# Mixing layer: the combined matrix applied before the decayed scores instead of after them, and net back moved by one unit

## What was changed

`mix_values` now multiplies the transposed r by `wc` and stands right behind the scores in unit 0; ScalarE copies the result to `vv` in that unit. `mix_out`, now in unit 1, multiplies the decayed scores, as weights, by `vv`, which gives the sum in token layout in bank b2. `net_back` stands at the end of unit 1 instead of unit 0, `net_high` goes from unit 0 to unit 1 and `net_low` from unit 1 to unit 2. The waits follow. The renamed tile and semaphores are left out of the diff.

```diff
@@ -518,13 +518,13 @@
                     return
                 silu_pair(i, 2 * q + 1)
                 high(i, 2 * q + 1)
-                if q == 0 and mixes(i - 2):
-                    net_high(i - 2)
                 if q == 0 and i:
                     take_ffn(i)
-                if q == 1 and mixes(i - 1):
-                    act.wait_ge(zd_done, i - 1)
-                    nc.scalar.copy(zd[:], b2[:]).then_inc(zd_ready, 1)
+                if q == 0 and mixes(i - 1):
+                    act.wait_ge(vv_done, i - 1)
+                    nc.scalar.copy(vv[:].rearrange("p n d -> p (n d)"), b1[:]).then_inc(vv_ready, 1)
+                if q == 1 and mixes(i - 2):
+                    net_high(i - 2)
                 if q == 2 and mixes(i):
                     normalise(0, r, xm, r_ready, i)
                 if q == 3 and mixes(i):
@@ -769,7 +769,7 @@
                         dve.wait_ge(mix_done, i - 1)
                         dve.wait_ge(xr_ready, i - 1)
                         wait(dve, xs_ready, i - 2)
-                        nc.vector.tensor_tensor(xn[:], b1[:].rearrange("p (n d) -> p n d", d=D), xr[:],
+                        nc.vector.tensor_tensor(xn[:], b2[:].rearrange("p (n d) -> p n d", d=D), xr[:],
                                                 ALU.add).then_inc(xn_ready, 1)
                         statistics(1, xn, xn_ready, i - 1)
                     leaves(i, q)
@@ -783,7 +783,7 @@
                     for b, bank in enumerate((b2, b0)):
                         dve.wait_ge(s_done, BPG * (i - 2) + b + 1)
                         nc.vector.tensor_tensor(pt[:, b, :], bank[:, 0:MW], mask[:], ALU.mult).then_inc(pt_ready, 1)
-                if q == 1 and mixes(i - 2):
+                if q == 2 and mixes(i - 2):
                     net_low(i - 2)
                 if q == 1 and mixes(i):
                     wait(dve, xr_ready, i - 1)
@@ -1017,13 +1017,15 @@
             def mix_turn(i):
 
                 pe.wait_ge(r_ready, i)
-                wait(pe, xn_ready, i - 1)
+                if mixes(i - 2):
+                    pe.wait_ge(ffn_in_ready, GROUPS + i - 2)
                 transposes(b1, r, rd_done)
 
             def mix_scores(i):
 
                 pe.wait_ge(rd_ready, i)
                 pe.wait_ge(ffn_in_ready, GROUPS)
+                wait(pe, xn_ready, i - 1)
                 for b, bank in enumerate((b2, b0)):
                     nc.tensor.matmul(bank[:, 0:T], rd[:, b, 0:P], rd[:, b, 1:1 + T], start=True, stop=True)
                     nc.tensor.matmul(bank[:, T:MW], rd[:, b, P:2 * P], rd[:, b, 1 + P:1 + T],
@@ -1031,27 +1033,28 @@
 
             def mix_values(i):
 
+                for j in range(TILES):
+                    b, u = divmod(j, UT)
+                    last = nc.tensor.matmul(b1[:, j * D:(j + 1) * D], rd[:, b, 1 + u * P:1 + (u + 1) * P], wc[:],
+                                            start=True, stop=True)
+                last.then_inc(vv_done, 1)
+
+            def mix_out(i):
+
+                pe.wait_ge(vv_ready, i)
                 for b in range(BPG):
                     pe.wait_ge(pt_ready, BPG * i - BPG + b + 1)
-                    nc.tensor.matmul(b2[:, b * T:(b + 1) * T], r[:, b * UT, :], pt[:, b, 0:T], start=True, stop=False)
-                    last = nc.tensor.matmul(b2[:, b * T + P:(b + 1) * T], r[:, b * UT + 1, :], pt[:, b, T:MW],
+                    nc.tensor.matmul(b2[:, b * T:b * T + P], pt[:, b, 0:P], vv[:, b * UT, :], start=True, stop=True)
+                    nc.tensor.matmul(b2[:, b * T + P:(b + 1) * T], pt[:, b, P:T], vv[:, b * UT, :],
+                                     start=True, stop=False)
+                    last = nc.tensor.matmul(b2[:, b * T + P:(b + 1) * T], pt[:, b, T:MW], vv[:, b * UT + 1, :],
                                             start=False, stop=True)
-                last.then_inc(zd_done, 1)
-
-            def mix_out(i):
-
-                pe.wait_ge(zd_ready, i)
-                if mixes(i - 1):
-                    pe.wait_ge(ffn_in_ready, GROUPS + i - 1)
-                for j in range(TILES):
-                    last = nc.tensor.matmul(b1[:, j * D:(j + 1) * D], zd[:, j * P:(j + 1) * P], wc[:],
-                                            start=True, stop=True)
                 last.then_inc(mix_done, 1)
 
             def net_back(i):
 
                 pe.wait_ge(ln2_ready, i)
-                pe.wait_ge(rd_ready, min(i + 1, GROUPS))
+                pe.wait_ge(vv_ready, min(i + 1, GROUPS))
                 transposes(b1, ln2, fd_done)
 
             def unit(i, q):
@@ -1071,7 +1074,7 @@
                 if n == 0:
                     return
                 if q == 1 and mixes(i - 1):
-                    mix_values(i - 1)
+                    mix_out(i - 1)
                 if q == 1 and i:
                     if i == 1:
 
@@ -1086,8 +1089,7 @@
                 outputs(before, (2 * q - 2) % STEPS)
                 if q == 0 and mixes(i - 1):
                     mix_scores(i - 1)
-                if q == 2 and mixes(i - 1):
-                    mix_out(i - 1)
+                    mix_values(i - 1)
                 if q == 3 and mixes(i):
                     mix_turn(i)
                 if n == 4:
```

More of the change, by code:

```diff
@@ L140, in hybrid_kernel @@
         pt = sb("pt", [P, BPG, MW])
-        zd = sb("zd", [P, GT])
+        vv = sb("vv", [P, TILES, D])
         xr = sb("xr", [P, TILES, D])
@@ L235, in hybrid_kernel @@
         pt_ready = sem("pt_ready")
-        zd_done = sem("zd_done")
-        zd_ready = sem("zd_ready")
+        vv_done = sem("vv_done")
+        vv_ready = sem("vv_ready")
         mix_done = sem("mix_done")
```

## The program it belongs to

```python
r = layernorm(x)
v = r @ W_write.T
wk = r shifted by one token            # key of token s is r[s - 1]
S[t, s] = r[t] . wk[s]                 # scores
M[t, s] = gamma ** (t - 1 - s) if t > s else 0
reads = (S * M) @ v
x = x + r + alpha * (reads @ W_read.T) # the layer returns r + ..., and x is the residual
```

```python
logits = x @ W_in.T + b_in
# each tree is walked by the signs of its logits; silu of the nodes on the walk, zero elsewhere
out = masked @ W_out.T
```

## Baseline

| what | value |
|---|---|
| median time | 252.3 us |
| profiled execution, its own time | 251.84 us |
| span of the profiled execution | 250.0 us |
| TensorE matmuls busy | 243.2 us, 97% |
| VectorE busy | 202.8 us, 81% |
| ScalarE busy | 187.0 us, 75% |
| GpSimd busy | 185.7 us, 74% |

### Profiler output for the unedited kernel

How to read it: one execution, slowest core, us unless ns; L and a number is a source line. 1 busy time by engine, 2 the same in 40 slices (tenths; PEclk the granted TensorE clock), 3 DMA queues, 4 the chain that set the end, 5 groups by cost and what they waited for, 6 DMA issues and landing times.

```text
span 250.0 us, 3518 instructions
## 1 busy us (share of the span) xinstructions
PE 243.2 (97%) x1168; PEld 193.5 (77%) x1184; DVE 202.8 (81%) x431; ACT 187.0 (75%) x275; POOL 185.7 (74%) x143
## 2 busy tenths in 40 slices
PE   8999999899999999999999999999999999999994
PEld 3689887687878787878878787878888677777772
DVE  3999789997979695979969695979769795868793
ACT  2488778889889766869946995869944995778671
POOL 2452466998989897779969799679949787778760
PEclk9999999999999999999999999999999999999999
DMA  6900000000000000000000000000000001000101
GB/s 214 427 22 3 1 0 3 0 0 1 4 0 0 0 3 0 0 0 4 1 0 0 0 3 0 0 0 3 14 29 3 0 0 43 0 3 0 42 0 42
DMA packets 5202, 5.40 MB, mean 22 GB/s; under 512 B 385, under 2 KB 4673, under 8 KB 4929
## 3 DMA queue, kind: packets, MB, share of 16 engines
q1 hardware_dynamic: 4672, 4.78, 5.3%
q10 hardware_dynamic: 512, 0.40, 0.5%
HBM read 4.14 MB, written 1.05 MB: 21 GB/s over the span
## 4 chain that ended last, share of the span: by engine, by line
PE 83%; DVE 9%; POOL 2%; issue 2%; ACT 1%; another core or an unknown queue 1%; DVEq 0%
PE ps L977 32%; PE ps L940 10%; PE ps L942 10%; PE ps L941 10%; PE ps L834 4%; PE ps L874 3%; PE ps L891 3%; DVE leaf_side L714 2%; DVE act_buf L696 2%; PE ps L973 2%; POOL al L337 2%; PE ps L906 1%; PE ps L851 1%; PE ps L861 1%; PE ps L1028 1%
## 5 line engine op out<-in xcount | busy, mean ns | idle before, releaser
L337 POOL TENSOR_TENSOR al<-act_buf,ah 128x1024 fp32r<-128x1024 f32 x62 | 147.8, 2407 | 34.4 <-ACT ah L480 34.4
L480 ACT CAST ah<-act_buf 128x1024 fp32r<-128x1024 f32 x62 | 65.2, 1051 | 1.9
L472 ACT ACTIVATE act_buf<-act_buf 128x1024 f32<-128x1024 f32 x47 | 49.7, 1058 | 19.5 <-DVE act_buf L696 19.5
L940 PE MATMUL ps<-xh,win_lo 128*128 128x512 f32 x128 | 54.7, 427 | 0.0
L977 PE MATMUL ps<-ah,wout_lo 128*128 128x512 f32 x128 | 52.2, 408 | 0.0
L942 PE MATMUL ps<-xh,win_hi 128*128 128x512 f32 x128 | 50.5, 395 | 0.0
L977 PE MATMUL ps<-ah,wout_hi 128*128 128x512 f32 x128 | 50.4, 394 | 0.0
L941 PE MATMUL ps<-xl,win_hi 128*128 128x512 f32 x128 | 50.4, 394 | 0.0
L714 DVE SCALAR_TENSOR_TENSOR leaf_side<-ps,nbias,side 128x512 bf16<-128x512 f32 x64 | 43.8, 742 | 0.0
L696 DVE SCALAR_TENSOR_TENSOR act_buf<-ps,col_sb,leaf_side 128x512 f32<-128x512 f32 x64 | 43.4, 741 | 0.0
L977 PE MATMUL ps<-al,wout_hi 128*128 128x512 f32 x128 | 40.6, 397 | 0.2 <-POOL al L337 0.2
(11 more groups left out here) (111 smaller groups left out, 305.9 us busy)
## 6 DMA issues: line engine op xcount, KB each, us to landing
xs<-in_x SPq DMA_DIRECT2D x4, 256.0 KB, 4.1
act_buf<-in_w_in SPq DMA_DIRECT2D x1, 1024.0 KB, 6.8
act_buf<-in_w_out SPq DMA_DIRECT2D x1, 1024.0 KB, 8.7
out_tokens<-xs SPq DMA_DIRECT2D x3, 256.0 KB, 2.2
bits<-in_bits_c SPq DMA_DIRECT2D x1, 576.0 KB, 9.7
sq_sb<-in_squares ACTq DMA_DIRECT2D x1, 256.0 KB, 3.9
out_tokens<-xs SPq DMA_DIRECT2D x2, 128.0 KB, 1.8
qk_sb<-in_q_k ACTq DMA_DIRECT2D x1, 64.0 KB, 3.2
```

The source lines that it names most:

```text
L337: nc.gpsimd.tensor_tensor(al[:, a, :, :], act_buf[:, a, :, :], ah[:, a, :, :].bitcast(F32), ALU.subtract).then_inc(low_ready, 1)
L472: nc.scalar.activation(act_buf[:, t % ABUF, :, :], act_buf[:, t % ABUF, :, :], ACT.Silu).then_inc(pair_acts, 1)
L480: nc.scalar.copy(ah[:, a, :, :], act_buf[:, a, :, :]).then_inc(high_ready, 1)
L940: nc.tensor.matmul(bank, lo, rhi, start=start, stop=False)
```

## A guess before measuring

The prediction took TensorE, busy for 97% of the span, as the bound. Its terms, -0.3 (own work) + 2.2 (leaf sides) + 0.9 (GpSimd in round 6), made +2.8 us: 255.1 us, range 253.5 to 256.2.

## On the chip

Slower: a run takes 1.5% more time than it did.

The changed kernel takes 255.95 us (median of 4 runs, 255.89 to 256.75), the kernel before 252.42 us beside it. The ratio is 1.0148, with a 95% interval of 1.0131 to 1.0165: 3.5 us slower. The profiled execution has a span of 254.1 us, against 250.0.

What follows compares the result with a forecast made beforehand.

Steps and rivals of the forecast that it cites:

- The two waits: TensorE waiting for VectorE's second pair of leaf sides in rounds 3 to 6, 2.2 us; for GpSimd in round 6, 0.9 us.
- the first: TensorE's own matmuls: at most 0.1 us saved in each of four groups, taken as -0.3 us.
- the second: Logits tile 3 of unit 3, rounds 3 to 6: TensorE waits 0.56 us each for leaf sides, +2.2 us.
- the third: Start of round 6: TensorE's 0.16 us wait for GpSimd's low part grows by 0.9 us.
- the copies on ScalarE: ScalarE's copies only change places, and vv is ready well before the output needs it; no cost.
- The second wait: Start of round 6, GpSimd's low part: VectorE's chain 0.68 us later, TensorE 0.24 earlier, 0.9 us more.

## Review

### Why the prediction was right, and which terms were off

The forecast was 255.1 us (253.5 to 256.2), slower; 255.95 us was measured, 3.5 us above the kernel before. The two waits were the right ones. Of the three terms of the sum (-0.3 + 2.2 + 0.9 = 2.8 us) the first had the wrong sign, the second was too small and the third a little too large, and the measured time lies 0.25 us below the top of the range. That the copies on ScalarE would cost nothing was right: TensorE has no wait for them in the changed kernel.

**The cause.** TensorE was the bound before, and in two places it now waits for another engine. The larger: VectorE's subtraction for the net's low part (net_low, 0.68 us) was moved between the two pairs of leaf sides in unit 2, while the product with the combined matrix left unit 2 of TensorE. TensorE then reaches logits tile 3 of unit 3 before the second pair of leaf sides is done and waits 0.62 us, in each of four rounds. With that subtraction alone moved behind the decision, where VectorE idles 0.88 us, the kernel took 253.77 us, 2.2 us less than the changed kernel, and TensorE's path lost 2.37 of its 3.77 us of growth. That is the main cause: about 2.4 of the 3.8 us.

**It takes both moves in rounds 3 to 5.** With an extra VectorE instruction of 0.68 us in that place, the kernel before took 253.26 us (252.27 without it): unit 3 grew by 0.00 us in rounds 3 to 5 and by 0.60 in round 6, where no product stood in unit 2. Where the product was put back into unit 2 of rounds 3 to 5 of the changed kernel, as useless work of 2.4 us, the time on TensorE rose by 0.34 us only (256.77 us against 255.95 for the kernel). The prediction said both: little slack left in rounds 3 to 5, and a small one to begin with in round 6.

**The size of that term was too small.** The prediction had 0.56 us a round, 2.2 us. It measured 0.62 us for the wait and 0.11 more as it ends (0.34 us instead of 0.23 to the next matmul); in round 6 that 0.11 stood there before the change too. Over the rounds 2 to 6 that is 2.85 us. Round 6 was taken to have 0.12 us of slack left like the others; it had none, and its unit 3 grew by 0.59 us. The subtraction was a little cheaper than assumed, as it set the leaf sides back by 0.60 us and not by 0.68. Two other things were missed, and they weighed more. The slack was read from the end of the leaf sides to the start of tile 3 as 0.92 us, with nothing for the signal between the engines; an extra VectorE instruction there that set them back by 2.09 us (258.97 us for the kernel) lengthened unit 3 by 1.32 in rounds 3 to 5, and with the 0.11 that leaves a slack of 0.88. And the product was taken at 0.80 us, the distance from its start to the next matmul, but the matmul behind it is followed at 0.32 us instead of 0.23: moving it moves 0.89 us. So TensorE comes to tile 3 with no slack even without the subtraction, which costs the 0.11 us at the end of a just-in-time wait in rounds 2 to 5 (unit 3 +0.12 us with the subtraction out of the way).

**The second wait was right, a little high.** At the start of round 6 TensorE waits for GpSimd's low part. The prediction had 0.9 us more; it measured 0.73: unit 0 grew by 0.37 us though the transposes of 0.36 us left it. (The reported wait grew from 0.16 to 0.69 us; the rest is the late start one output step before it.) Its reason there was both a later chain on VectorE, by 0.68 us, and an earlier TensorE, by 0.24. The runs show that either can make the wait alone. With the chain later and TensorE's work as before (the extra VectorE instruction of 0.68 us in the kernel before), unit 0 of round 6 grew by 0.59 us. With the chain at its old length (the subtraction behind the decision) the reported wait was still 0.69 us, and with the product then put back into unit 2 of round 5 it was 0.15 us, and the time did not rise (253.55 against 253.77 us). In the changed kernel the chain is 0.60 us later, and TensorE, held up by 0.72 us in unit 3 after losing the 0.89 of the product, only 0.17 earlier: 0.77 us, near the 0.73 measured.

**TensorE's own work did not shrink.** This step failed. The prediction took 0.3 us off, since six products of 128 columns at 0.20 us would replace 1.30 us of wider ones. (The saving was given as at most 0.10 us a group; four of them would be 0.4 and not 0.3.) The six take 0.22 us each, 1.34 us from the start of the first (150.72) to the start of the transposes behind them (152.06), where two of 256 and two of 128 columns took 1.30. Both forms have 768 columns, and they cost nearly the same. The 0.20 came from the 0.80 of the four, which leaves a part in the next distance. This term is +0.04 us in each of four rounds, +0.16 in all.

**The sum as measured**, on TensorE's path: 2.37 (the subtraction in front of the leaf sides) + 0.48 (0.12 of just-in-time starts in rounds 2 to 5) + 0.73 (GpSimd in round 6) + 0.16 (matmuls) = 3.74 us, and 3.77 were read from the first unit of round 2 to the last of round 7. The medians of the two kernels differ by 3.5 us.

### What to carry to other kernels

When one engine is the bound, read for each unit of work how much later than needed the other engines' results could arrive, and treat that slack as used by the work that stands in the unit: taking work out of a unit of the bounding engine spends its slack just as adding work to the other engine does. Before moving an instruction that nobody waits for soon, look for an idle stretch of its engine; here the same 0.68 us cost 2.4 us over four rounds in front of a result that was due, and nothing in a stretch of 0.88 us where the engine waited anyway. Read what a group of small matmuls costs from the length of the whole unit with and without it, not from its start to the next start: here 0.89 us against 0.80.

### What the hardware showed that was not expected

- A VectorE subtraction of 128 x 512 elements, added to the kernel before, took 0.68 us with one operand in PSUM and 2.17 us with both in SBUF, while GpSimd ran its own subtractions; GpSimd's pair of them then took 5.19 us in place of 4.79. At the end of the kernel before, where GpSimd is idle from 241.82 us on, VectorE subtractions with both operands in SBUF take 0.68 us each at the same 128 x 512 elements (two in the second row), and 1.23 us at 128 x 1024. So it is the company and not the place of the operands alone that costs:

```profile
242.51 1.23 DVE L813 TENSOR_TENSOR al<-act_buf,ah 128x1024 fp32r<-128x1024 f32 x1
243.65 1.28 DVE L818 TENSOR_TENSOR al<-act_buf,ah 128x512 fp32r<-128x512 f32 x2
```

  The Trainium skill, page "SBUF — State Buffer", section "Who interferes with whom", says that "A DVE instruction with two SBUF inputs contends with a GpSimd instruction that reads SBUF"; the section "Summary: rules for kernel authors" of that page says that the one issued second is blocked until the first finishes. The trace agrees: VectorE's instruction began at 132.73, 0.80 us after GpSimd's first of two, which ended at 131.93 + 2.41 = 134.34, and VectorE's ended 0.56 us later, at 134.90. GpSimd's second, begun at 134.31, took 2.81 us instead of 2.41.
- A wait of TensorE between matmuls of 512 columns costs 0.11 us beyond its length: after each one, for the leaf sides or for GpSimd, the second matmul follows at 0.34 us instead of 0.23. This holds even where no wait is reported, as in unit 3 of round 2 of the changed kernel, where tile 3 starts 0.25 us behind the matmul before it:

```profile
106.61 0.40 PE L942 MATMUL ps<-xh,win_hi 128*128 128x512 f32 x1
106.86 0.51 PE L940 MATMUL ps<-xh,win_lo 128*128 128x512 f32 x1
107.20 0.39 PE L941 MATMUL ps<-xl,win_hi 128*128 128x512 f32 x1
```
